# Second attention of a vision tower: passes begin with normalised rows and the bias stands ahead of the maxima; the second mixture of experts begins with a routed expert

**Trace summary.** One profiled execution on the slowest core, in us unless ns is written; L12 is line 12 of the kernel. 1 busy time (PEld: TensorE's weight loads), 2 busy tenths in 40 slices (PEclk: granted clock), 3 DMA queues, 4 the chain that ended last, 5 costly groups with the idle time before them and its releaser, 6 DMA issues.

```text
span 544.8 us, 9913 instructions
## 1 busy us (share of the span) xinstructions
PE 404.5 (74%) x3253; PEld 357.4 (66%) x3253; DVE 363.7 (67%) x849; ACT 250.0 (46%) x491; POOL 242.6 (45%) x243
## 2 busy tenths in 40 slices
PE   5899989885368999999963266574678435889991
PEld 4778877664168999999952145454456325779991
DVE  5767767764569999999982464679875334454542
ACT  1245555544327888888840043344555425122230
POOL 0103665665554445445477788856101221234410
PEclk9999989985559999999995677788887566899998
DMA  8996111111166999999854747664443420143101
GB/s 284 406 412 228 65 57 50 54 60 53 59 205 190 311 326 319 314 319 317 293 191 134 132 108 131 111 116 83 66 67 59 45 61 13 63 141 118 63 0 59
DMA packets 102238, 82.85 MB, mean 152 GB/s; under 512 B 69406, under 2 KB 74942, under 8 KB 102078
## 3 DMA queue, kind: packets, MB, share of 16 engines
q1 hardware_dynamic: 96062, 69.58, 43.5%
q0 software_dynamic: 6144, 12.87, 7.9%
HBM read 56.40 MB, written 29.94 MB: 158 GB/s over the span
## 4 chain that ended last, share of the span: by engine, by line
PE 49%; DVE 23%; DMA 13%; issue 6%; SPq 3%; ACT 3%; DVEq 0%; POOL 0%; POOLq 0%; ACTq 0%
PE psum L1480 36%; DMA work<-qkv_flat 4%; PE psum L1801 4%; DMA qkv_flat<-work 3%; SPq L571 2%; DVE y_rows L868 2%; PE psum L1622 2%; PE psum L1700 2%; PE psum L1528 1%; DMA gate_w<-in_gate_w 1%; DVE work L964 1%; DVE N_low L873 1%; PE psum L1491 1%; DVE work L860 1%; DVE H L935 1%
## 5 line engine op out<-in xcount | busy, mean ns | idle before, releaser
L1368 POOL DMA_INDIRECT expert_rows<-row,slots x64 | 63.2, 987 | 51.1 <-issue 26.6
L1480 PE MATMUL psum<-N_high,w_high 128*128 128x256 f32 (+1 forms) x264 | 83.3, 315 | 3.3 <-DVE N_low L873 2.2
L1375 POOL TENSOR_TENSOR w_low<-gu_w,w_high 128x768 fp32r<-128x768 f32 x30 | 55.7, 1856 | 60.6 <-ACT w_high L1194 60.6
L1480 PE MATMUL psum<-N_low,w_high 128*128 128x256 f32 (+1 forms) x264 | 80.6, 305 | 0.0
L1480 PE MATMUL psum<-N_high,w_low 128*128 128x256 f32 (+1 forms) x264 | 80.2, 304 | 0.0
L1394 POOL DMA_INDIRECT spare<-expert_results,used_slots x48 | 49.2, 1024 | 19.0 <-issue 12.5
L1480 PEld LDWEIGHTS psum<-N_high,w_high 128*128 128x128 f32 x264 | 51.7, 196 | 3.8 <-issue 3.6
L1480 PEld LDWEIGHTS psum<-N_high,w_low 128*128 128x128 f32 x264 | 51.6, 195 | 0.0
L1480 PEld LDWEIGHTS psum<-N_low,w_high 128*128 128x128 f32 x264 | 51.5, 195 | 0.0
L1152 ACT ACT_TABLE_LOAD x35 | 44.9, 1283 | 9.4 <-DMA tok_b<-in_tok_b 8.7
L1480 PE MATMUL psum<-wqkv,NT 128*128 128x256 f32 x96 | 37.5, 551 | 0.5 <-ACT NT L1271 0.5
(11 more groups left out here) (223 smaller groups left out, 1090.4 us busy)
## 6 DMA issues: line engine op xcount, KB each, us to landing
gu_w<-in_gu_w SPq DMA_DIRECT2D x32, 384.0 KB, 4.2
expert_rows<-zeros SPq DMA_DIRECT2D x2, 4096.0 KB, 23.0
dn_w<-in_dn_w SPq DMA_DIRECT2D x32, 256.0 KB, 3.5
xrows<-expert_rows SPq DMA_DIRECT2D x32, 256.0 KB, 3.8
expert_results<-y_rows SPq DMA_DIRECT2D x32, 256.0 KB, 3.6
gu_w<-in_w SPq DMA_DIRECT2D x9, 384.0 KB, 3.7
room<-comb_flat SPq DMA_DIRECT2D x4, 784.0 KB, 4.5
qkv_flat<-work SPq DMA_DIRECT2D x8, 384.0 KB, 2.6
```

Of the source, the lines that this page charges most:

```text
L1368: pool.indirect_dma_start(table, bass.IndirectOffsetOnAxis(ap=slots[:, t, k:k + 1], axis=0), row[t % 2][:], None, bounds_check=E0 * ROWS - ...
L1375: nc.gpsimd.tensor_tensor(gu_low[u][:], gu_w[u][:].rearrange("p k n -> p (k n)"), gu_high[u][:].bitcast(F32), ALU.subtract).then_inc(gu_lo ...
L1480: mm = nc.tensor.matmul(dst, a, b, start=(n == 0), stop=(n == len(terms) - 1))
```

**Old kernel.**

| what | value |
|---|---|
| median of 3 runs | 543.36 us (541.69 to 552.29) |
| profiled execution, own time | 546.58 us |
| its span in the trace | 544.8 us |
| PE busy | 404.5 us, 74% |
| DVE busy | 363.7 us, 67% |
| ACT busy | 250.0 us, 46% |
| POOL busy | 242.6 us, 45% |
| chain that ended last | PE 49%, DVE 23%, DMA 13%, issue 6% |

**Computes.**

```python
h = h + attn1(layernorm(h))
def attn1(x):                               # x: normalised rows
    Q, K, V = x @ wq + bq, x @ wk + bk, x @ wv + bv
    Q, K, V = (a.reshape(B * 16, S, 16) for a in (Q, K, V))   # heads by a flat reshape
    ctx = softmax(Q @ K.T / 4) @ V          # per head
    out = ctx.reshape(B, S, E) @ wo + bo + x
    return (out - mean(out)) * rsqrt(var(out) + 1e-5) * gamma + beta
h = h + moe1(layernorm(h))
def moe1(x):
    comb = top-2 weights of sigmoid(x @ router_weight), normalised, as [token, 8]
    y = sum over e of comb[:, e] * ((silu(x @ w_gate[e]) * (x @ w_up[e])) @ w_down[e])
    return y + (silu(x @ sw_gate) * (x @ sw_up)) @ sw_down
```

**Patch.** On TensorE a pass now begins with the turning of the normalised rows; the k and v products stand ahead of the scores; the context of a tile is turned and projected at the end of the pass in which it was computed, one pass earlier than before. The output bias is a third product of one row, so GpSimd no longer makes `residual`; VectorE adds the normalised rows themselves, which now have three buffers. VectorE begins a pass with the sum of the projection and the new rows, combines tile t+1 instead of t, and adds the q, k, v bias ahead of the maxima. In the second mixture the first expert is a routed one, whose down product is scaled by its routing weight as it is added to the rows (`add_first_expert`); the shared expert is second and starts the PSUM sums, so no bank is cleared; the output leaves in three parts.

```diff
@@ SyncE
-            spread_weights(0)
+            spread_weights(1, 1)
...
-            sp.wait_ge(final_ready, TILES // 2)
-            for im in range(2):
-                sp.dma_start(out...[im], H[SLOT * im:SLOT * im + S, :, :])
+            for pairs, lo, hi in ((2, 0, 4), (3, 4, 6), (4, 6, 8)):
+                sp.wait_ge(final_ready, pairs)
+                for im in range(2):
+                    sp.dma_start(out...[im, :, lo:hi, :], H[SLOT * im:SLOT * im + S, lo:hi, :])
@@ VectorE, second attention (order of a pass after the change)
+            for t in range(-1, TILES + 3):
+                add_residual(t - 3)        # waits for projected1(t - 3), adds N1[t % 3]
+                new_rows(t)
+                row_stats(Z[(t - 3) % 2][:], stats_z)
+                combine(t + 1, (7, 6))
+                moments_of(stats_z, moments_z, var_z)
+                combine(t + 1, (5, 4, 3, 2, 1, 0))
+                scale_heads(t - 2)
+                scale_residual(t - 3)
+                finish_stream(t - 3)
+                row_stats(H[:, t + 1, :], stats_n)
+                row_stats(H[:, t - 3, :], stats_h)
...
+                key_pairs(t - 1)
+                add_qkv_bias(t)
+                final_rows(t - 3)
+                largest_scores1(t - 1)
+                shift_scores(t - 1)
@@ VectorE, second mixture
+            def add_first_expert(h):
+                ve.wait_ge(down1_done, h + 1)
+                for t in range(HT * h, HT * (h + 1)):
+                    ins = nc.vector.scalar_tensor_tensor(H[:, t, :], psum[:, 4 + t // 2, (t % 2) * D:(t % 2 + 1) * D],
+                                                         comb1[:, 0, t:t + 1], H[:, t, :], ALU.mult, ALU.add)
+                ins.then_inc(first_added, 1)
...
             for b in range(TILES // 2):
+                ve.wait_ge(down1_done, 2 * (E1 + 1) - (1 if b < TILES // 4 else 0))
@@ ScalarE
-            for b in range(4, 8):
-                ins = nc.scalar.copy(psum[:, b, :], zeros[:, 0:psum.shape[2]])
@@ GpSimd
-                nc.gpsimd.tensor_tensor(residual[t % 3][:], N[t % 2][:], bo1[:], ALU.add)
@@ TensorE, second attention
-                product(psum[:, 3, D:2 * D], [(CXT1[t % 2][:, g, :], wo1[:, g, :]) for g in range(KD)])
+                ones = cols("valid")[0:1, :]
+                product(psum[:, 3, D:2 * D], [(CXT1[t % 2][:, g, :], wo1[:, g, :]) for g in range(KD)]
+                        + [(ones, bo1[0:1, :])])
...
             for t in range(TILES + 4):
+                turn_rows1(t)
                 turn_probs1(t - 2)
-                turn_results(t - 3)
                 turn_final_rows(t - 4)
-                project_results(t - 3)
+                project_queries(t)
                 route(t - 4)
                 attend(t - 2)
-                turn_rows1(t)
                 turn_queries_and_keys(t - 1)
-                project_queries(t)
+                project_keys_and_values(t)
                 score_pairs(t - 1)
-                project_keys_and_values(t)
+                turn_results(t - 2)
+                project_results(t - 2)
@@ TensorE, second mixture (the start, after the change)
             gate_up(0, 0)
             gate_up(0, 1)
             pe.wait_ge(hid1_ready, 1)
+            down(0, 0, alone=True)
+            gate_up(1, 0)
             pe.wait_ge(comb_ready, 1)
             nc.tensor.transpose(psum[0:E1 * TILES, 2, 0:P], comb1..., cols("ident"))
+            down(0, 1, alone=True)
+            gate_up(1, 1)
+            pe.wait_ge(first_added, 1)
+            down(1, 0, alone=True)
+            gate_up(0, 0)
+            pe.wait_ge(first_added, 2)
+            down(1, 1, alone=True)
+            gate_up(0, 1)
+            down(0, 0)
```

More of the change, by code:

```diff
@@ L246, in vit_tower @@
         CXT1 = two("CXT1", [P, KD, P])
-        residual = [sb(f"residual{n}", [P, D]) for n in range(3)]
+        N1 = N + [sb("N2", [P, D])]
         stats_n, stats_z, stats_h = (sb(f"stats_{x}", [P, 6]) for x in "nzh")
@@ L599, in _ @@
                     load_queries_and_keys(t - 1)
+                    if among(t + 1):
+                        load_values(t - 1)
+                if among(t - 2):
+                    move_results(t - 2)
+                if among(t - 1) and not among(t + 1):
                     load_values(t - 1)
                 if among(t - 2):
-                    move_results(t - 2)
                     load_results(t - 2)
@@ L617, in _, with spread_weights @@
             sp.wait_ge(comb_stored, 32)
-            def spread_weights(n):
-                at = bass.ds(n * (2 * TOKENS), 2 * TOKENS)
+            def spread_weights(first, experts):
+                at = bass.ds(first * TOKENS, experts * TOKENS)
                 sp.dma_start(comb_b[:, at], comb_flat.rearrange("a i q -> (a i q)")[at].partition_broadcast(P)
                              ).then_inc(comb_loaded, 16)
-            spread_weights(0)
+            spread_weights(1, 1)
             with sp.Fori(0, (E1 - 4) // 2) as i:
                 sp.wait_ge(comb_loaded, i * 16 + 16)
-                spread_weights(i + 1)
+                spread_weights(i * 2 + 2, 2)
                 for u in range(2):
@@ L631, in _ @@
             sp.wait_ge(comb_loaded, 16 * (E1 // 2 - 1))
-            spread_weights(E1 // 2 - 1)
+            spread_weights(E1 - 2, 2)
             next_w1(E1, 0)
-            sp.wait_ge(final_ready, TILES // 2)
-            for im in range(2):
-                sp.dma_start(out.rearrange("(t i) q f -> i q t f", i=2)[im],
-                             H[SLOT * im:SLOT * im + S, :, :]).then_inc(out_stored, 16)
-            sp.wait_ge(out_stored, 32)
+            for pairs, lo, hi in ((2, 0, 4), (3, 4, 6), (4, 6, 8)):
+                sp.wait_ge(final_ready, pairs)
+                for im in range(2):
+                    sp.dma_start(out.rearrange("(t i) q f -> i q t f", i=2)[im, :, lo:hi, :],
+                                 H[SLOT * im:SLOT * im + S, lo:hi, :]).then_inc(out_stored, 16)
+            sp.wait_ge(out_stored, 96)
         def tile_of(t):
@@ L924, in combine @@
                 other = rows[TOP0 - 1]
-                if t > 0:
+                if t > 0 and TOP0 - 1 in ranks:
                     ve.wait_ge(gathered[t % 3], 16 * TOP0 * (t // 3 + (1 if t % 3 else 0)))
-                for k in reversed(range(TOP0)):
+                for k in ranks:
                     if t == 0:
@@ L938, in combine @@
                         steps.wait_but_newest()
-                steps.wait()
-                steps.do(nc.vector.tensor_tensor(stream, stream, other, ALU.add))
-                ve.sem_inc(combined, 1)
+                if 0 in ranks:
+                    steps.wait()
+                    nc.vector.tensor_tensor(stream, stream, other, ALU.add).then_inc(combined, 1)
             def row_stats(src, stats):
@@ L1021, in final_rows @@
                                         ).then_inc(n3_ready, 1)
-            for t in range(TILES + 3):
-                if among(t):
-                    combine(t)
+            for t in range(-1, TILES + 3):
                 if among(t - 3):
@@ L1028, in _ @@
                 if among(t):
-                    row_stats(H[:, t, :], stats_n)
+                    new_rows(t)
                 if among(t - 3):
+                    ve.wait_ge(z_ready, t - 2)
                     row_stats(Z[(t - 3) % 2][:], stats_z)
-                if among(t):
+                if among(t + 1):
+                    combine(t + 1, (7, 6))
+                if among(t - 3):
+                    if not among(t + 1):
+                        steps.wait()
+                    moments_of(stats_z, moments_z, var_z)
+                if among(t + 1):
+                    combine(t + 1, (5, 4, 3, 2, 1, 0))
+                if among(t - 2):
+                    scale_heads(t - 2)
+                if among(t - 3):
+                    scale_residual(t - 3)
+                    finish_stream(t - 3)
+                if among(t + 1):
+                    ve.wait_ge(combined, t + 2)
+                    row_stats(H[:, t + 1, :], stats_n)
+                if among(t - 3):
+                    (steps.wait_but_newest if among(t + 1) else steps.wait)()
+                    row_stats(H[:, t - 3, :], stats_h)
+                if among(t + 1):
                     (steps.wait_but_newest if among(t - 3) else steps.wait)()
@@ L1036, in _ @@
                     steps.wait()
[L1037 to L1047, removed]
+                    moments_of(stats_h, moments_h, var_h)
                 if among(t - 1):
                     key_pairs(t - 1)
[L1050 to L1054, removed]
+                if among(t):
+                    add_qkv_bias(t)
                 if among(t - 3):
@@ L1082, in _, with joined, hidden_product, hidden_low @@
             steps.do(nc.vector.tensor_scalar(choice[:], choice[:], 0.0, None, ALU.add))
+            def joined(h):
+                return (x.rearrange("p (m q) -> p m q", q=S) for x in (silu1[h][:], psum[:, 2 * h + 1, 0:HALF]))
```

(124 more changed lines are left out.)

51 lines of the change are left out of this document (17 added, 34 removed).

**Predicted.** No engine was taken as full: a round trip in each pass bounds the second attention, the way of the routing weights the second mixture's start. 543.4 + 2 (attention) - 6 (mixture) - 3 (output) = 536.4, so 536 us, range 524 to 547.

**Effect.** Run time went up by 1.8%.

The changed kernel takes 555.28 us (median of 4 runs, 553.28 to 556.59) against 545.25 us before (median of 4 runs, 541.69 to 552.29): ratio 1.0185, 95% interval 1.0137 to 1.0233. It is slower, by about 10 us.

What follows compares the result with a forecast made beforehand.

Steps and rivals of the forecast that it cites:

- a second ring: Second attention: projection, sum, new rows and their turning, then context turned, written, read and projected in the same pass; 16.9 us plus bias.
- Nothing won: Second attention: at 16.5 to 17.5 us per pass the change gains nothing; attention 2 us longer, within -5 to +10.
- one interval of 16.4 us: Second attention before the change: one pass from one q, k, v bias to the next, through store, read by head and score products.
- The forecast's own terms: Second attention, per pass: scaled context to sum 9.8 us, turned probabilities to context product 4.6, sum and rows 1.8, scaling 0.7, bias half.
- The ring's size: Second attention: a pass expected at 16.5 to 17.5 us, from 16.9 us plus about half a microsecond for the bias product.
- The drain stays as it is.: End of the second attention: the drain was taken to be unchanged by the change; no separate size given.
- The first q, k, v bias would wait for gathers: Start of the second attention: the sum of tile t+1 stands ahead of the first bias and waits for its gathers.
- the other side: Second attention: 19 us per pass, scaling behind combining on VectorE, transfers behind others; 553 us; slower by over 2%: chance 0.13.
- The q, k, v ring: Second attention, bias to bias through store, read and score products: without scores and maxima, some 3 us shorter than 16.4 us.
- The mixture, 6 us: Start of second mixture: routed expert without spread weights fills 6.1 idle us, saves slow clock, less VectorE's eight scaled additions; 6 us.
- the output, 3 us: Kernel end: output leaves earlier; 7.5 us from last addition to end of span becomes about 4, winning 3 us.

**Why the prediction was wrong.**

The forecast was 536 us, range 524 to 547; the kernel takes 555.28 us against 545.25, a ratio of 1.0185. The main cause is the context's way through memory: the change reads a tile's context back and projects it in the pass that made it, and the next pass cannot begin before that projection, so each pass became a chain without overlap of 18.0 us, where sums had come every 15.7 us. Seven passes of it are 16.1 us, which is more than the mixture won. The bias as a one-row product lies on that chain: without it the passes took 17.0 us and the kernel 545.82 us, ratio 0.9974. With the context projected one pass later and the combining put ahead of the sum, all else of the change kept, the passes took 15.5 us and the kernel 538.86 us, ratio 0.9892.

- **That a second ring would be closed, and its path.** Right: sum, new rows, probabilities, context, store, load and projection stand in the chain of each pass that still makes new rows (five of seven); in the last two the projection leads straight to the probabilities.
- **"Nothing won", the attention 2 us longer in all.** This is the step that failed, and most of the miss. The forecast compared the new ring with one interval of 16.4 us between two additions of the q, k, v bias. The sums, which is what the end hangs on, came every 15.7 us, the last two passes 16.7 and 13.5 us. The forecast's own terms (9.8, 4.6, 1.8, 0.7 and half a microsecond for the bias) add up to 17.4 us: 1.7 us per pass more than the sums before, 12 us over seven passes, where it put 2 us. Measured were 2.3 us per pass, 16.1 us; the attention as a whole became 14.6 us longer.
- **The ring's size, 16.5 to 17.5 us.** Too small, 18.0 us, which is the other 4 us. The term that was mis-sized is the output bias as a third product of one row, put at half a microsecond; it takes 1.2 us (two instructions, 1.22 us, granted clock 0.50), and the kernel without it has passes 1.06 us shorter (126.19 against 118.74 us over seven). With the context projected one pass later the same product took 0.69 us at a granted clock of 1.00. From the turned probabilities to the end of the context product, put at 4.6 us, it is 4.6 to 6.4 us: the turning takes 1.91 us at 0.50 instead of 1.09 at 1.00. The 9.8 us from the scaled context to the sum held but for the bias (11.0 us on average after, 1.15 of it the bias): they were read in the last pass before, where the four products of the projection took 2.07 us, as after. An instruction of the one-row product takes 0.61 us, one of the full products ahead of it 0.52 (2.07 us for four). The Trainium skill, "TensorE: Matmul & The Clock Gate", section "Why this matters for your kernels", has a single product over 32 rows take the same time as one over 128. This case's trace has nearly the same for one row.
- **"The drain stays as it is."** Wrong. In the kernel before, the last two passes took 16.7 and 13.5 us: the probabilities of the last tile were turned (432.73 us) and the tile ahead of it was projected (435.58 us) in one pass. After, the two take 18.2 and 17.4 us, at a granted clock of 0.50 where the kernel before had 0.60 in its last 30 us of sums. Of the 16.1 us, 5.4 were lost here.
- **The first q, k, v bias would wait for gathers.** It did, at no cost: the last gather (293.40, 2.65 us) and the combining stand right ahead of it in the chain, yet it starts at 300.47 us, before the change at 301.26 us.
- **The reason given for the other side, 19 us per pass at 553 us.** The number came close, the reason did not. It had the scaling of the context wait behind the combining on VectorE, and the transfers behind others; in the trace VectorE is idle for 1.6 to 4.9 us before the scaling, waiting for the context product.
- **The q, k, v ring made 3 us shorter.** The first passes, before any context returns, show it: 15.0 to 15.3 us between biases instead of 17.6. But with the context a pass later and the combining ahead of the sum, the kernel is no shorter from first to last sum (108.44 us) than with the whole attention of before (108.19 us), so the 3 us are not to be seen in the time. Once the ring through memory is open another one follows, through VectorE in its fixed order; in the kernel with only the context moved it was 17.0 us, with 5.4 us of waiting at the sum. There the combining, whose last gathers had been issued by 364 us, stood behind the sum at 398.50 us and began only after it; put ahead of the sum, it cut the wait to 1.0 to 2.2 us as long as there were rows to combine. The Trainium skill, "PSUM — Partial Sum Buffer", section "Engine vs sequencer instructions", calls VectorE's queue strict FIFO; the trace agrees.
- **The mixture, 6 us, and the output, 3 us.** Right in size: 5.5 and 2.6 us in the trace, and with only this half of the change the kernel takes 538.37 us, ratio 0.9853. The mixture's reason was right too: in its start TensorE is idle for 1.5 us instead of 5.2, and busy for 13.3 us at a granted clock of 0.89 instead of 15.2 us at 0.79. The output's was in part luck. From the last addition to the end of the span it went from 7.5 to 6.2 us, where the forecast had about 4, and the last of the six transfers was issued at 547.2 us, 2.0 us behind the last addition; the other 1.2 us came from two of the four additions being made ahead of the end of the last down product.

**What to carry to other kernels.**

In a loop that is pipelined over tiles, write down every path that goes from one pass into the next, engine order included, and compare the longest with the measured spacing of the same event in the kernel before, averaged over all passes, not with one interval of another event. A round trip through memory belongs a whole pass away from its consumer: moving the consumer into the producer's pass saved a pass of delay on paper and here made a pass 2.3 us longer on average. When an engine with a fixed order waits at one instruction, put work that is ready ahead of that wait.

**What was not expected of the hardware.**

A product with a single row of weights takes TensorE about as long as a full one: 1.22 us for its two instructions at the lower clock, beside 2.07 us for four full ones, and 0.69 us at the higher.

The order of a loop also moved the clock of its products. From the first sum to the last the granted clock was 0.75 in the kernel before and 0.66 after; it stayed at 0.66 when the one-row product was taken out, and was 0.75 again when the context was projected one pass later. In the changed kernel TensorE was idle for 3.0 to 3.8 us ahead of all but the last projection, and projection and turning ran at 0.50 in most passes: 2.07 us for four instructions and 1.91 us for eight, where the kernel before had 1.13 and 1.09 us at 1.00. That the idle time is what lowered the clock was read from the traces and not tried by itself, and two rows do not fit it simply: one projection began at the full level after 3.08 us of idle time, and the turning still took 1.91 us with the context one pass later.

On the ring the one-row product cost more than the addition on GpSimd that it replaced (0.77 us per tile in the kernel before), which lay off the path.
